# A four-quarter state-space scan that begins after the first 1024 forward tokens, with the rest of its preparation placed inside the scan

### Which function is being tuned?

```python
def _mamba(x, in_proj_w, conv_w, conv_b, x_proj_w, dt_proj_w, dt_proj_b, A_log, Dvec, out_proj_w):
    xz = x @ in_proj_w.T
    xs, z = jnp.split(xz, 2, axis=-1)
    xs = silu(causal_conv4(xs, conv_w) + conv_b)
    dbc = xs @ x_proj_w.T
    dt = jax.nn.softplus(dbc[..., :DT_RANK] @ dt_proj_w.T + dt_proj_b)
    Bm = dbc[..., DT_RANK:DT_RANK + D_STATE]
    Cm = dbc[..., DT_RANK + D_STATE:]
    A = -jnp.exp(A_log)
    dA = jnp.exp(dt[..., None] * A)
    dBu = dt[..., None] * Bm[:, :, None, :] * xs[..., None]
    _, hs = jax.lax.associative_scan(combine, (dA, dBu), axis=1)      # h = dA * h + dBu
    y = jnp.einsum('blds,bls->bld', hs, Cm) + xs * Dvec
    y = y * jax.nn.silu(z)
    return y @ out_proj_w.T

y_fwd = _mamba(xn, *fp)
y_bwd = jnp.flip(_mamba(jnp.flip(xn, 1), *bp), 1)
return y_fwd + y_bwd + x
```

### Which lines change?

The first quarter's part of the preparation (silu of the first forward half, its dt, u, and the forward B and C) is done ahead of the loop; the rest is issued from inside the loop by the functions `beside` of TensorE and VectorE and by cases in ScalarE's loop. Whole-row operations of 2048 columns become two of 1024. PA holds the forward preparation and PB the backward convolution; silu of z goes through PB alone. Quarter 0 has nine "D" units where it had seven, the first five in a row. One Ln on a tile of zeros is added ahead of the first softplus. ScalarE and no longer VectorE copies the first turned u. The transfers that place the backward B and C are issued at unit 12.

```diff
-PART_AT = (2, 5)
-TURN_U, COPY_U = 9, 11
-KINDS = ("DDADAADADAADADAA"
+TURN_U, COPY_U = (13, 13, 9), (15, 15, 11)
+SUM_AT = (9, 11, 2)
+KINDS = ("DDDDDAADADAADADA"
          "DADAADADAADADAAD"
-         "ADADAADADAADADAA"
-         "DAADADAADAADAAAD")
+         "DADAADAADAADADAA"
+         "DAADAADADAADAAAD")
...
 # SyncE
+            bc_rows(0)
+            sp.wait_ge(s_bcd[0], 64)
             for m in range(UNITS):
                 ph, s, k = m // NS, m % NS, m % CRING
+                if m == 2:
+                    for h in range(2):
+                        sp.wait_ge(s_bcs[0][h], 16 * 2 * SPLIT)
+                elif m == 12:
+                    bc_rows(1)
+                elif m == 2 * NS:
+                    sp.wait_ge(s_bcd[1], 64)
...
 # GpSimd
                 product(m)
+                if m == 5:
+                    split_low_two()
...
 # ScalarE
-            silu_xs(0, PA)
-            silu_xs(1, PB)
-            dt_abs(0, PA)
-            dt_exp(0)
-            dt_abs(1, PB)
-            dt_exp(1)
-            dt_log(0)
-            dt_log(1)
-            silu_z(0, PA)
-            silu_z(1, PB)
+            silu_xs(0, 0, PA)
+            silu_xs(0, 1, PA)
+            act.wait_ge(s_pads, 4)
+            nc.scalar.activation(gn[:, 0, :], nil[:, :], ACT.Ln, bias=1.0)
+            dt_abs(0, 0, PA[:, 0:HALF])
+            dt_log(0, 0)
             act.wait_ge(s_dt, 1)
             act.wait_ge(s_aneg, 1)
...
+                if m == 1:
+                    copy_u(0)
+                elif m == 4:
+                    for h in range(2):
+                        silu_xs(1, h, PB)
+                    for d in range(2):
+                        for h in range(2):
+                            silu_z(d, h)
+                elif m == 11:
+                    dt_abs(0, 1, third)
+                    dt_log(0, 1)
+                elif m in (NS + 6, NS + 11):
+                    dt_abs(1, m // (NS + 11), third)
+                    dt_log(1, m // (NS + 11))
+                if ph < 3 and s == COPY_U[ph]:
                     copy_u(ph + 1)
                 if m + 1 < UNITS and KINDS[m + 1] == "A":
                     scale_u(m + 1)
...
 # TensorE
             conv(0, PA)
+            pe.wait_ge(s_xs, 1)
+            dtproj(0, 0, PA[:, 0:HALF])
+            pe.wait_ge(s_xs, 2)
+            bcrows(0, PA[:, 3 * BANK:4 * BANK])
             conv(1, PB)                      # turn_b(0) after its first half
-            (bcrows, dtproj, gate of both directions, turns of B and u)
             pe.wait_ge(s_sel, 1)
-            pe.wait_ge(s_z, 1)
+            quarter_done(1)
...
+            def beside(m):
+                if m == 0:
+                    turn_u(0)
+                elif m == 1:
+                    pass
+                elif m in (2, 3):
+                    for h in range(2):
+                        gate(m - 2, h)
+                elif m == 5:
+                    bcrows(1, PB[:, 0:BANK])
+                elif m == 7:
+                    turn_b(1, PB[:, BANK:2 * BANK])
+                elif m == 8:
+                    pe.wait_ge(s_bT, 2)
+                    dtproj(0, 1, third)
+                elif m == NS + 3:
+                    pe.wait_ge(s_uT, 2)
+                    dtproj(1, 0, third)
+                elif m == NS + 8:
+                    quarter_done(3)
+                    dtproj(1, 1, third)
+                elif m // NS < 3 and m % NS == TURN_U[m // NS]:
+                    if m < 2 * NS:
+                        quarter_done(2 if m < NS else 4)
+                    turn_u(m // NS + 1)
...
 # VectorE
             dve.wait_ge(s_base, 1)
-            split_high(0, PA)
+            dt_relu(0, 0, PA[:, 0:HALF])
+            split_high(0, PA[:, 3 * BANK:4 * BANK])
+            copy_b(0, PA[:, 2 * BANK:3 * BANK])
             split_low(0)
-            dt_relu(0, PA)
-            split_high(1, PB)
-            dt_relu(1, PB)
-            dve.wait_ge(s_bTp, 1)
-            nc.vector.tensor_copy(row[:, R_CW:R_CW + 1024], third).then_inc(s_bT, 1)
             dt_sum(0, 0)
             dt_x(0, 0)
-            dve.wait_ge(s_uTp, 1)
-            dve.wait_ge(s_bcd[0], 64)
-            dve.wait_ge(s_split[0], 4)
-            nc.vector.tensor_copy(uT[0], third).then_inc(s_uT, 1)
+            def beside(m):
+                ph, s = m // NS, m % NS
+                if m == 5:
+                    split_high(1, PB[:, 0:BANK])
+                elif m == 7:
+                    copy_b(1, PB[:, BANK:2 * BANK])
+                elif m == 8:
+                    dt_relu(0, 1, third)
+                elif m == NS + 4:
+                    dt_relu(1, 0, third)
+                elif m == NS + 8:
+                    dt_relu(1, 1, third)
+                elif ph < 3 and s == SUM_AT[ph]:
+                    dt_sum((ph + 1) // 2, (ph + 1) % 2)
+                elif ph < 3 and s == SUM_AT[ph] + (3 if ph == 2 else 1):
+                    dt_x((ph + 1) // 2, (ph + 1) % 2)
```

More of the change, by code:

```diff
@@ L138, in hybrid_block @@
         xn = flat[:, 9216:9216 + HALF].rearrange("p (g c) -> p g c", c=CH)
-        planes = [ap[:, :, :].rearrange("p b n -> p (b n)").bitcast(BF16)[:, 0:SPLIT * BANK].rearrange("p (a n) -> p a n", a=SPLIT)
-                  for ap in (v, xsb)]
+        planes = [ap.bitcast(BF16)[:, 0:SPLIT * BANK].rearrange("p (a n) -> p a n", a=SPLIT)
+                  for ap in (v[:, :, :].rearrange("p b n -> p (b n)"), xin[:, :, :].rearrange("p t n -> p (t n)"))]
         rest = [tmpA[:, 0:BANK], tmpB[:, 0:BANK]]
@@ L334, in _, with bc_rows @@
                 sp.dma_start(ew3[:, e, :], w3[e]).then_inc(s_ewt, 16)
-            for d in range(2):
+            def bc_rows(d):
                 sp.wait_ge(s_whole, d + 1)
@@ L367, in _ @@
                     else:
-                        sp.wait_ge(s_zf, 2)
+                        sp.wait_ge(s_zf, 4)
                     ph, s = SHARED[j] // NS, SHARED[j] % NS
@@ L417, in _, with split_low_two @@
             pool.wait_ge(s_x1, 2)
[L420 to L423, removed]
+            def split_low_two():
+                pool.wait_ge(s_split[1], 2)
+                nc.gpsimd.tensor_copy(planes[1][:, 1, :], rest[1]).then_inc(s_split[1], 1)
+                pool.wait_ge(s_split[1], 3)
+                nc.gpsimd.tensor_tensor(planes[1][:, 0, :], rest[1], planes[1][:, 1, :], ALU.subtract).then_inc(s_split[1], 1)
             def product(m):
@@ L576, in _, with silu_xs, silu_z @@
-            dt_abs(0, PA)
-            dt_exp(0)
-            dt_abs(1, PB)
-            dt_exp(1)
-            dt_log(0)
-            dt_log(1)
-            silu_z(0, PA)
-            silu_z(1, PB)
+            def silu_xs(d, h, src):
+                act.wait_ge(s_cf, 2 * d + h + 1)
+                cols = slice(h * HALF, (h + 1) * HALF)
+                nc.scalar.activation(xs[:, d, cols], src[:, cols], ACT.Silu, bias=pd[:, d, PD_CB:PD_CB + 1]).then_inc(s_xs, 1)
+            def silu_z(d, h):
+                act.wait_ge(s_zf, 2 * d + h + 1)
+                cols = slice(h * HALF, (h + 1) * HALF)
+                nc.scalar.activation(zs[:, d, cols], PB[:, cols], ACT.Silu).then_inc(s_z, 1)
@@ new lines, in dt_abs @@
+            def dt_abs(d, h, src):
+                r, part = 2 * d + h, dt[:, d, h * HALF:(h + 1) * HALF]
+                act.wait_ge(s_dtp, r + 1)
+                if r:
+                    act.wait_ge(s_rel, 2 * r + 2)
+                    nc.scalar.activation(part, src, ACT.Abs, bias=pd[:, d, PD_DTB:PD_DTB + 1]).then_inc(s_abs, 2)
+                    return
+                for q in range(2):
+                    if q:
+                        act.wait_ge(s_rel, 1)
+                    nc.scalar.activation(half_cols(part, q), half_cols(src, q), ACT.Abs, bias=pd[:, d, PD_DTB:PD_DTB + 1]).then_inc(s_abs, 1)
@@ new lines, in dt_log @@
+            def dt_log(d, h):
+                part = dt[:, d, h * HALF:(h + 1) * HALF]
+                act.wait_ge(s_abs, 4 * d + 2 * h + 2)
+                nc.scalar.activation(part, part, ACT.Exp, scale=-1.0).then_inc(s_exp, 1)
+                act.wait_ge(s_exp, 2 * d + h + 1)
+                nc.scalar.activation(part, part, ACT.Ln, bias=1.0).then_inc(s_spl, 1)
+            silu_xs(0, 0, PA)
+            silu_xs(0, 1, PA)
+            act.wait_ge(s_pads, 4)
+            nc.scalar.activation(gn[:, 0, :], nil[:, :], ACT.Ln, bias=1.0)
@@ L593, in state @@
                     if place_of(m) == 2:
-                        act.wait_ge(s_uT, ph + 1 + (m % NS > COPY_U and ph < 3))
+                        act.wait_ge(s_uT, ph + 1 + (ph < 3 and m % NS > COPY_U[ph]))
                     if same_place(m) is None:
-                        act.wait_ge(s_z, 2)
+                        act.wait_ge(s_z, 4)
                     else:
@@ L611, in copy_u @@
                     act.wait_ge(s_scl, TILES * used)
-                nc.scalar.copy(uT[ph % 2], third).then_inc(s_uT, 1)
+                if ph == 0:
+                    act.wait_ge(s_bcd[0], 64)
```

(84 more changed lines are left out.)

15 lines of the change are left out of this document (removed).

### What did one profiled run look like?

The page is one execution under the profiler, slowest core; times in us unless marked ns, Lnnn a source line. Parts: engine busy times, 40 slices in busy tenths (PEclk is TensorE's granted clock), DMA queues, the critical chain, the costliest instruction groups (busy, mean ns, idle before and its releaser), DMA issues.

```text
span 403.3 us, 4788 instructions
## 1 busy us (share of the span) xinstructions
PE 345.8 (86%) x1602; PEld 169.4 (42%) x1602; DVE 313.7 (78%) x334; ACT 248.7 (62%) x484; POOL 203.5 (50%) x113
## 2 busy tenths in 40 slices
PE   1589699655989969899799998996999999999993
PEld 0557643222544525454255454644435323332330
DVE  2967524647999998999999998897984867856563
ACT  1335143989969995699686998479342453343331
POOL 2400000104879975889678897765623333344443
PEclk9999699968899989999899999998999999999999
DMA  9400001245446553465834654444036222052221
GB/s 171 137 1 2 2 0 33 68 131 160 150 166 201 195 181 129 154 208 182 276 129 162 205 208 164 165 136 126 35 128 166 77 80 71 18 179 96 89 78 26
DMA packets 26311, 49.27 MB, mean 122 GB/s; under 512 B 9312, under 2 KB 13408, under 8 KB 26288
## 3 DMA queue, kind: packets, MB, share of 16 engines
q1 hardware_dynamic: 23520, 47.59, 36.4%
q10 hardware_dynamic: 2768, 1.39, 1.8%
HBM read 47.00 MB, written 1.18 MB: 119 GB/s over the span
## 4 chain that ended last, share of the span: by engine, by line
PE 46%; DVE 19%; ACT 15%; issue 12%; POOL 5%; DMA 1%; POOLq 0%; SPq 0%; DVEq 0%; ACTq 0%
PE PA L955 14%; PE PB L979 7%; ACT scl L622 6%; PE PB L888 6%; DVE arena L1259 4%; DVE hst L1259 4%; ACT arena L604 4%; PE PA L870 3%; POOL arena L432 3%; PE PB L943 2%; POOL prod L432 2%; DVE PA L1252 2%; PE PA L800 2%; PE PB L800 2%; PE PB L785 2%
## 5 line engine op out<-in xcount | busy, mean ns | idle before, releaser
L1259 DVE TENSOR_TENSOR_SCAN arena<-arena,PA 128x1024 f32<-128x1024 f32 x43 | 97.3, 2277 | 6.6 <-ACT arena L604 3.4
L888 PE MATMUL PB<-arena,cst 128*128 128x512 f32 x168 | 82.2, 613 | 0.0
L458 POOL TENSOR_TENSOR xsb<-xsb,arena 128x512 f32<-128x512 f32 x32 | 40.7, 1271 | 61.8 <-DVE arena L1391 61.6
L604 ACT ACTIVATE arena<-dt,Aneg 128x1020 f32<-128x1020 f32 x64 | 71.1, 1145 | 0.0
L432 POOL TENSOR_TENSOR arena<-arena 128x1024 f32<-128x1024 f32 x22 | 53.8, 2450 | 32.0 <-DVE arena L1259 31.1
L677 ACT ACTIVATE dt<-PA 128x1024 f32<-128x1024 f32 x32 | 32.8, 1026 | 57.1 <-PE PA L955 57.1
L1384 DVE TENSOR_TENSOR dt<-dt,PA 128x1024 f32<-128x1024 f32 x32 | 39.1, 1221 | 28.1 <-ACT dt L677 27.4
L622 ACT ACTIVATE scl<-xin,row 128x128 f32<-128x128 f32 x152 | 46.7, 398 | 9.5 <-PE PA L870 9.5
L1259 DVE TENSOR_TENSOR_SCAN hst<-arena,PA 128x1024 f32<-128x1024 f32 x21 | 47.8, 2275 | 3.3 <-issue 1.8
L622 ACT ACTIVATE scl<-tmpA,row 128x128 f32<-128x128 f32 x152 | 46.6, 397 | 5.3 <-PE PA L870 5.3
L870 PE MATMUL PA<-cst,scl 128*128 128x128 f32 x304 | 41.5, 281 | 9.2 <-DVE arena L1259 5.5
(11 more groups left out here) (228 smaller groups left out, 426.6 us busy)
## 6 DMA issues: line engine op xcount, KB each, us to landing
arena<-bc_rows SPq DMA_DIRECT2D x32, 512.0 KB, 4.1
v<-bc_rows SPq DMA_DIRECT2D x16, 512.0 KB, 4.3
xsb<-bc_rows SPq DMA_DIRECT2D x16, 512.0 KB, 4.3
arena<-dispatch_rows SPq DMA_DIRECT2D x64, 128.0 KB, 3.0
u<-in_w SPq DMA_DIRECT2D x3, 512.0 KB, 4.6
arena<-in_kband ACTq DMA_DIRECT2D x2, 272.0 KB, 7.1
xsb<-in_x SPq DMA_DIRECT2D x2, 256.0 KB, 4.6
row<-in_rows SPq DMA_DIRECT2D x1, 512.0 KB, 5.4
```

The costliest lines, as they stand in the source:

```text
L458: nc.gpsimd.tensor_tensor(half_cols(acc, n // NE), half_cols(acc, n // NE), gb[:, n % 2, :], ALU.add).then_inc(s_acc, 1)
L604: nc.scalar.activation(decay_cols(decay, d), decay_cols(dt[:, d, hf * HALF:(hf + 1) * HALF], d), ACT.Exp, scale=Aneg[:, d, s]).then_inc(s_ ...
L888: last = nc.tensor.matmul(PB[:, HALF + q * BANK:HALF + (q + 1) * BANK], ident, prod[k][:, q * BANK:(q + 1) * BANK], start=False, stop=stop ...
L1259: nc.vector.tensor_tensor_scan(scan_order(hst[m % HRING], d), scan_order(decay, d), scan_order(slot, d), 0.0, ALU.mult, ALU.add).then_inc( ...
```

### How long did it take before?

| | |
|---|---|
| median of 3 runs | 405.19 us (404.98 to 407.33) |
| the profiled execution | 406.42 us, its span 403.3 us |
| TensorE busy | 345.8 us (86% of the span) |
| VectorE busy | 313.7 us (78%) |
| ScalarE busy | 248.7 us (62%) |
| GpSimd busy | 203.5 us (50%) |
| first scan starts, last scan starts | 93.1 us, 292.6 us |

### Faster or slower?

New time over old: 1.0315, so slower.

The changed kernel takes 418.95 us (median, 417.68 to 421.38) where the kernel before takes 406.03 us beside it: ratio 1.0315, with a 95% interval of 1.0275 to 1.0354. It is 12.9 us slower. The profiled execution is one of 418.17 us, with a span of 416.3 us. Of the four executions of the last kernel in the experiments (both causes taken away) two, at 402.62 and 402.72 us, fall in the chip's slower state, so that kernel is judged by the other two, 395.80 and 399.86 us.

A forecast was written before the change was run, and what follows sets the result against it. VectorE was taken to bound the kernel where the change acts. An 18.5 us earlier start less 8.7 of added work left 9.8; stalls of 3.4, 1.3 and about 1 left about 4, giving 401.0 us, range 394 to 407.

The forecast's parts named there:

- The start: Ahead of the first scan: first product at 73.3 us, 15.8 us earlier, with the lost 2.73 us wait for ScalarE 18.5.
- VectorE's added work: Returning on VectorE: two products 2.4, backward split 1.8, copy of B 0.7, three relus 3.8, together 8.7 us.
- the size of VectorE's waits: VectorE's waits inside the scan: stalls of 3.4 us at unit 4 and 1.3 at unit 5, other small waits about 1.
- the silu block: ScalarE's six silus, two table loads and a scaling before unit 4's decay: decay at 91.9, wanted at 88.5, stall 3.4 us.
- "about 1" for everything else: Small waits around the dt block at unit 11 and in the second quarter, with TensorE getting 3.7 us more: about 1 us.
- the sum: 18.5 us of earlier start, 9.8 left after VectorE's added 8.7, then stalls of 3.4, 1.3 and about 1: about 4 remain.
- The strongest way to the other side: ScalarE and TensorE, both near full, make VectorE wait at several units, costing 8 us more: 409 us; no own chance given.
- rows of C: Transfers of the backward planes hold back the rows of C; named among the waits costing 8 us more, not sized alone.

### Why was the prediction wrong?

The prediction was 401.0 us with a range of 394 to 407; the kernel took 418.95 us, where the kernel before took 406.03. (A unit is one scan instruction of VectorE; there are 64, sixteen to a quarter. The kernel before starts unit 32 95.1 us after unit 0, the changed kernel 127.4 us after it.)

The start was forecast rightly. The argument was that the forward B and C rows, copied out at about 61.6 us, and the twelve transfers behind them set the first multiplication of VectorE at 73.3 us. It came at 72.77, and the first scan at 74.03 in place of 93.06. The transfers took 7.58 us to issue, against 7.57 before.

VectorE's added work was forecast at 8.7 us and measured 10.5 (103.9 us busy between units 0 and 32, against 93.4). One cast in the split of the backward B and C took 2.11 us where the forward one, ahead of the loop, took 0.43, and that alone is 1.7 us.

The step that failed is the size of VectorE's waits. They were put at 3.4 and 1.3 us around the silu block and "about 1" for everything else. The first two were sized well: 3.68 and 1.10 us, though both moments behind the first (when VectorE wants the decay of unit 4, and when it is there) came later than forecast, after a wait of 2.54 us at unit 3 that the sum did not have. Everything else was not 1 us: VectorE's idle time between units 0 and 32 grew by 21.9 us, from 1.7 to 23.6, where the sum had 5.7. That is 16.2 us too little, and nearly the whole miss. The prediction compared busy times with the length of a quarter (ScalarE 41.64 of 45 us before, TensorE 40.41 of 45) and took what was left as room. It did not walk the queues. The strongest way to the other side, as the prediction had it, named waits on ScalarE and TensorE, table reloads, and rows of C held back by transfers, and priced them at 8 us more, 409 us. The waits and reloads were there, and worth 16 us more than the sum had. The rows of C play no part that the trace shows: between units 1 and 36 no wait of VectorE names GpSimd, which uses them, or a transfer.

The first scan starts 19.0 us earlier, and up to unit 32 the kernel pays 32.3 us for it: 10.5 of added work on VectorE, which the prediction had nearly right, and 21.9 of idle time, which it had not. The main cause of the measured outcome is thus that the work placed inside the scan starves VectorE, in two ways of about equal size:

- **Places in the queues.** Three moves of one unit each (a relu of VectorE, the turn of u on TensorE, the turn and copy of the backward B), with no work changed, brought 418.95 us down to 408.81. The clearest place: in the backward softplus ScalarE's Abs waits for a semaphore of VectorE's relu of the same PSUM columns, the relu stood behind unit 20, and ScalarE stood 7.52 us with only the decays up to unit 21 written. With the relu alone behind unit 19 the wait was 3.36 us and the kernel took 415.78 us. The Trainium skill's page "PSUM — Partial Sum Buffer" says under "Engine vs sequencer instructions" that the queues of ScalarE, VectorE and GpSimd are strictly first in, first out. The trace agrees: no decay was written in those 7.52 us, although slots of the ring came free.
- **ScalarE's blocks between decays.** Each of the three softplus parts in the loop is 5.9 us from the start of Abs to the end of the second table load, against a ring of four decays. The one behind the 7.52 us made it 13.4 us without a decay, and VectorE waited 3.78 us for that of unit 22. With all of ScalarE's in-loop preparation left out the kernel took 410.44 us, 8.5 less; with Exp and Ln of the backward half alone left out, 412.39. Part of it is table loads: with Exp in place of Ln it took 414.49. The Trainium skill's page "ScalarE: Activation LUTs" says under "Table sets: the hidden batching unit" to batch calls by set of tables, and that one set holds both exp and ln. Here the measurement differs: each Ln among the Exps cost two loads of 1.28 us all the same, so in this kernel the two did not share one, and the Ln on zeros ahead of the first softplus saved nothing: the Exp behind it loaded again, at 61.30 us.

With both taken away at once the kernel took 395.80 and 399.86 us, ratio 0.9768 (0.9673 to 0.9863) to the kernel before. VectorE's idle time up to unit 32 was 4.3 us there, and its added work, 10.3 us, was still in. So the early start less the added work is a gain, as the prediction had it, and what it missed is the price in waits of placing the rest inside the scan. The silus of the block at unit 4 were no bargain either: with them ahead of the loop again the first scan started 4.4 us later, and the kernel took 418.41 us, the same.

The three moves together gave more than expected (10.1 us against 7.9), while the turn of u one unit later had given 1.8 us alone, where its wait was 3.6. Alone, that move let the wait at unit 36 grow from 1.1 to 2.5 us; with all three, that wait was gone. The move of the backward B gave only 0.8 us in the whole kernel, as ScalarE's softplus part became the next thing that VectorE waited for.

What stays open: 2.6 us of idle time more than before (4.3 against 1.7) remain with both causes out; its largest single wait is 1.1 us, and no run took it apart. Nor do the runs divide ScalarE's part fully between its blocks. The kernel with both causes out leaves work out, so it is no kernel to use; the best that does all the work, at 408.81 us, is still not faster than the kernel before (ratio 1.0089, 1.0043 to 1.0136).

### What carries over to other kernels?

When preparation moves inside a loop that one engine bounds, don't compare busy shares: for each moved piece write down who produces its input, behind which unit that producer stands in its own queue, and how many units the consumer can run ahead (here four decays, about 12 us). A queue slot one unit off cost 3 us here, more than most of the moved instructions themselves. An early start is worth its length less the work that it adds to the bounding engine and less the idle time that it creates later (here 19.0 less 10.5 less 21.9 us: a loss), so after such a change look first at the idle time of the bounding engine by stretch, then take the longest waits back through two links, not one.

### What did the runs show of the hardware?

TensorE's granted clock followed these waits. In the 3.8 us of the first z matmuls, behind a wait of 3.9 us, it was 0.50, and again in the 3.6 us of the dt projection at unit 8, behind 4.8 us in which TensorE was busy for 1.1 (its last wait there is 2.9 us); this is the lower of its two levels, 1.2 GHz:

```profile
81.30:85.10 3.80, 3.80 (x9) 1.27 (x10) 2.24 (x1) 1.97 (x2) 2.71 (x2) 0.50 0.43 140
...
109.80:113.40 3.60, 3.56 (x4) 1.51 (x5) 2.17 (x1) 0.70 (x1) 1.83 (x1) 0.50 0.48 163
```

At that clock the four matmuls of the dt projection took 3.78 us and not 1.88. With the three moves in, one of which (the backward B turned and copied one unit earlier) removes the wait ahead of them, they took 1.88 us again, and the clock of the first quarter rose from 0.85 to 0.90. This wait of TensorE was paid twice: once as idle time, once at the lower clock.

A cast of 128x512 to bf16 on VectorE took 2.11 us inside the loop and 0.43 ahead of it:

```profile
62.11 0.43 DVE L1234 CAST v<-tmpA 128x512 bf16<-128x512 f32 x1
...
100.72 2.11 DVE L1234 CAST xin<-tmpB 128x512 bf16<-128x512 f32 x1
```

GpSimd's product ran from 100.18 to 102.55 us, and the cast ended at 102.83. The Trainium skill's "GPSIMD Engine Reference" lists under "1. Specifications" the SBUF interfaces as shared with VectorE, with contention when VectorE runs in a 2-port mode or reads two inputs from SBUF. The times here fit a cast that waited for the product. The other kernels bear it out. In seven of the eight variants, too, the cast began behind the start of a product and took 2.11 to 2.33 us. With the silus ahead of the loop it began 0.14 us before the product and took 0.43 us; there the subtraction behind it, with both inputs in SBUF, took 2.74 us where it had taken 0.69:

```profile
99.61 0.43 DVE L1233 CAST xin<-tmpB 128x512 bf16<-128x512 f32 x1
99.75 2.51 POOL L439 TENSOR_TENSOR prod<-hst,arena 128x1024 f32<-128x1024 f32 x1 [0.81 <-PE PB L916]
100.07 2.74 DVE L1235 TENSOR_TENSOR tmpB<-tmpB,xin 128x512 f32<-128x512 f32 x1
```

So whichever of the two VectorE instructions began inside the product paid for it. No run was made to test this.
